# Rows placed between two loads, and a layer norm's scale carried in a column beside the rows: a post-norm decoder layer on one core

## What was changed

SyncE's order becomes, for batch n: transposed x of n+2 and token rows of n, then the placing of batch n-4, then context and expert weights of n. The rows in `x2` and `resid` get one column more (257 floats). It holds the scale of the next layer norm, which GpSimd now works out for each batch in `two_attentions` from the variance and the root that it already has, by four small operations; the placing waits for it and sends it along. In `batch_axis_attention` the first statistics on VectorE and the first root on GpSimd are taken out; ScalarE multiplies each row by its column, without a shift. The hunks left out fit slices to the width of 257, and names of semaphores and tiles.

```diff
@@ -316,13 +316,14 @@
         total = [m.sb(f"total{i}", [P, T]) for i in range(2)]
         total_rec = m.sb("total_rec", [P, T])
         prob_t = m.sb("prob_t", [CTX, T, P])
-        x2 = [m.sb(f"x2_{i}", [P, T, D]) for i in range(2)]
+        x2 = [m.sb(f"x2_{i}", [P, T, D + 1]) for i in range(2)]
 
         s = [m.sb(f"s{i}", [P, T, D]) for i in range(2)]
         stats = [m.sb(f"stats{i}", [P, T, 6]) for i in range(2)]
         mv = [m.sb(f"mv{i}", [P, T, 2]) for i in range(2)]
         var = [m.sb(f"var{i}", [P, T]) for i in range(2)]
         scaled_mean, shift = m.sb("scaled_mean", [P, T]), m.sb("shift", [P, T])
+        own_var = m.sb("own_var", [P, T])
         rstd = [m.sb(f"rstd{i}", [P, T]) for i in range(2)]
 
 
...
@@ -385,12 +386,14 @@
                     sp.dma_start(keep["w2"][:, 2 * k.n:2 * k.n + 2, :], dram["moe_w2_rows"][:, 2 * k.n:2 * k.n + 2, :])\
                       .then_inc(keep["experts_in"], 16)
 
-                def load(k):
+                def load_rows(k):
                     if k.off(2).there:
                         load_x_t(k.off(2))
                     wait(sp, s_ready[0], k.n - 1)
                     sp.dma_start(x_tok[k.par][:, :, :], dram["x_rows"][:, bass.ds(k.n * T, T), :])\
                       .then_inc(x_tok_in[k.par], 16)
+
+                def load_context(k):
                     wait(sp, v_mm, k.n - 1)
                     sp.dma_start(ctx_b[k.par][:, :, :], dram["ctx_t"][:, :, bass.ds(k.n * CTX, CTX)])\
                       .then_inc(ctx_in[k.par], 16)
@@ -399,18 +402,22 @@
                 def place_rows(k):
 
                     sp.wait_ge(x2_ready, k.n + 1)
+                    sp.wait_ge(x2_scale_ready, k.n + 1)
                     for t in range(T):
                         eighths = slice(t * P // T + k.n, (t + 1) * P // T, B)
                         sp.dma_start(resid[eighths, :, :], x2[k.par][:, t, :]).then_inc(x2_out[k.par], 16)
 
-                load(Batch(0, 0))
-                load(Batch(0, 1))
+                for n in range(2):
+                    load_rows(Batch(0, n))
+                    load_context(Batch(0, n))
                 load_later_weights()
-                for n in range(2, B + 3):
+                for n in range(2, B + 4):
                     if n < B:
-                        load(Batch(n // 2, n % 2))
-                    if n >= 3:
-                        place_rows(Batch((n - 3) // 2, (n - 3) % 2))
+                        load_rows(Batch(n // 2, n % 2))
+                    if n >= 4:
+                        place_rows(Batch((n - 4) // 2, n % 2))
+                    if n < B:
+                        load_context(Batch(n // 2, n % 2))
 
             @block.gpsimd
             def _(pool):
@@ -450,8 +457,19 @@
 
                         pool.wait_ge(rstd_ready[1], old.n + 1)
                         nc.gpsimd.tensor_tensor(scaled_mean[:, :], mv[1][:, :, 0], rstd[1][:, :], ALU.mult).then_inc(mean_scaled, 1)
+                        nc.gpsimd.tensor_tensor(own_var[:, :], mv[1][:, :, 1], rstd[1][:, :], ALU.mult).then_inc(own_var_step, 1)
                         wait_apart(pool, mean_scaled, old.n + 1)
                         nc.gpsimd.tensor_scalar(shift[:, :], scaled_mean[:, :], -1.0, None, ALU.mult).then_inc(shift_ready, 1)
+
+                        done = old.n * 3
+                        pool.wait_ge(own_var_step, done + 1)
+                        nc.gpsimd.tensor_tensor(own_var[:, :], own_var[:, :], rstd[1][:, :], ALU.mult).then_inc(own_var_step, 1)
+                        wait_apart(pool, own_var_step, done + 2)
+                        nc.gpsimd.tensor_scalar(own_var[:, :], own_var[:, :], EPS, None, ALU.add).then_inc(own_var_step, 1)
+                        pool.wait_ge(own_var_step, done + 3)
+                        wait(pool, x2_out[old.par], old.turn * T * 16)
+                        nc.gpsimd.tensor_tensor(x2[old.par][:, :, D], own_var[:, :], const["minus_half"][:, 0:T], ALU.pow)\
+                          .then_inc(x2_scale_ready, 1)
 
                 x_low(Batch(0, 0))
                 pipeline(step, plain_repeat(pool))
@@ -510,7 +528,7 @@
                     wait(act, x2_out[k.par], k.turn * T * 16)
                     act.wait_ge(shift_ready, k.n + 1)
                     for t in range(T):
-                        ins = nc.scalar.activation(x2[k.par][:, t, :], s[1][:, t, :], ACT.Identity,
+                        ins = nc.scalar.activation(x2[k.par][:, t, 0:D], s[1][:, t, :], ACT.Identity,
                                                    bias=shift[:, t:t + 1], scale=rstd[1][:, t:t + 1])
                     ins.then_inc(x2_ready, 1)
 
...
@@ -936,14 +952,14 @@
 
                 steps = Steps(pool, s["pool_step"])
 
-                def root(which, g, mv, rstd, shift):
-
-                    wait_apart(pool, s[f"{which}_var"], g + 1)
-                    steps.chain(nc.gpsimd.tensor_scalar(var[:, :], mv[:, :, 1], EPS, None, ALU.add))
-                    wait(pool, s["xh1_ready" if which == "x" else "xh2_ready"], g)
-                    steps.chain(nc.gpsimd.tensor_tensor(rstd[:, :], var[:, :], const["minus_half"][:, :], ALU.pow))
-                    steps.chain(nc.gpsimd.tensor_tensor(mean[:, :], mv[:, :, 0], rstd[:, :], ALU.mult))
-                    nc.gpsimd.tensor_scalar(shift[:, :], mean[:, :], -1.0, None, ALU.mult).then_inc(s[f"{which}_rstd"], 1)
+                def root(g):
+
+                    wait_apart(pool, s["h_var"], g + 1)
+                    steps.chain(nc.gpsimd.tensor_scalar(var[:, :], mv_h[:, :, 1], EPS, None, ALU.add))
+                    wait(pool, s["xh2_ready"], g)
+                    steps.chain(nc.gpsimd.tensor_tensor(rstd_h[:, :], var[:, :], const["minus_half"][:, :], ALU.pow))
+                    steps.chain(nc.gpsimd.tensor_tensor(mean[:, :], mv_h[:, :, 0], rstd_h[:, :], ALU.mult))
+                    nc.gpsimd.tensor_scalar(shift_h[:, :], mean[:, :], -1.0, None, ALU.mult).then_inc(s["h_rstd"], 1)
 
                 def scatter(g, tiles):
                     wait_apart(pool, s["slots_ready"], g + 1)
@@ -952,16 +968,14 @@
                 def residual(g):
                     pool.wait_ge(s["h_ready"], 2 * g + 2)
                     for i in range(2):
-                        rows = resid[:, g * NI + 2 * i:g * NI + 2 * i + 2, :]
+                        rows = resid[:, g * NI + 2 * i:g * NI + 2 * i + 2, 0:D]
                         nc.gpsimd.tensor_tensor(rows, rows, h_rows[:, 2 * i:2 * i + 2, :], ALU.add).then_inc(s["keep_done"], 1)
 
-                for n in range(-2, GROUPS + 2):
-                    if there(n + 2):
-                        root("x", n + 2, mv_x, rstd_x, shift_x)
+                for n in range(1, GROUPS + 2):
                     if there(n - 3) and n < GROUPS:
                         scatter(n - 3, range(0, 3))
                     if there(n - 1):
-                        root("h", n - 1, mv_h, rstd_h, shift_h)
+                        root(n - 1)
                         residual(n - 1)
                     if there(n - 3):
                         scatter(n - 3, range(3 if n < GROUPS else 0, NI))
@@ -970,20 +984,18 @@
             @block.scalar
             def _(act):
                 act.wait_ge(keep["weights_in"], 128)
-
-                def normalise(g, which, rows, out, rstd, shift, ready):
-                    act.wait_ge(s[f"{which}_rstd"], g + 1)
-                    for u in range(NI):
-                        ins = nc.scalar.activation(out[:, u, 0:D], rows(u), ACT.Identity, bias=shift[:, u:u + 1],
-                                                   scale=rstd[:, u:u + 1])
-                    ins.then_inc(ready, 1)
+                for par in range(2):
+                    act.wait_ge(x2_out[par], B // 2 * T * 16)
 
                 def first_rows(g):
 
                     if g >= 1:
                         for c in range(C):
                             bank_of.wait_full(act, "x", g - 1, c)
-                    normalise(g, "x", lambda u: resid[:, g * NI + u, :], xh1, rstd_x, shift_x, s["xh1_ready"])
+                    for u in range(NI):
+                        rows = resid[:, g * NI + u, :]
+                        ins = nc.scalar.activation(xh1[:, u, :], rows[:, 0:D], ACT.Identity, scale=rows[:, D:D + 1])
+                    ins.then_inc(s["xh1_ready"], 1)
 
                 def second_rows(g):
 
@@ -991,7 +1003,11 @@
                     if g >= SENDS:
                         for c in range(C):
                             bank_of.wait_full(act, "h", g - SENDS, c)
-                    normalise(g, "h", lambda u: h_rows[:, u, :], xh2[g % SENDS], rstd_h, shift_h, s["xh2_ready"])
+                    act.wait_ge(s["h_rstd"], g + 1)
+                    for u in range(NI):
+                        ins = nc.scalar.activation(xh2[g % SENDS][:, u, 0:D], h_rows[:, u, :], ACT.Identity,
+                                                   bias=shift_h[:, u:u + 1], scale=rstd_h[:, u:u + 1])
```

(43 more changed lines are left out.)

## What the kernel has to compute

```python
x = _layernorm(x + linear_attention(x))              # elu+1 features, 16 heads
x = _layernorm(x + cross_attention(x, ctx))          # 77 context rows a batch
x = _layernorm(x + ffn(x))

def _layernorm(x, axis=-1, eps=1e-05):
    m = jnp.mean(x, axis=axis, keepdims=True)
    v = jnp.var(x, axis=axis, keepdims=True)
    return (x - m) / jnp.sqrt(v + eps)

def ffn(hidden_states):
    ln1_out = ln(hidden_states, eps=1e-5) * ln1_weight + ln1_bias
    # attention among the 16 batches of one position (causal), 16 heads, 4 key heads
    hidden_after_attn = hidden_states + proj(attention(ln1_out))
    ln2_out = ln(hidden_after_attn) * ln2_weight + ln2_bias
    # 8 experts, the best 2 of each token
    return hidden_after_attn + moe(ln2_out)
```

## Baseline

| | before |
|---|---|
| time, median of 3 runs (lowest, highest) | 838.17 us (837.17, 844.68) |
| profiled execution: time, span | 846.86 us, 844.8 us |
| busy in the span: PE, DVE, ACT, POOL | 639.8, 569.7, 392.6, 305.9 us |
| 200 to 220 us, in the loop over batches: PE, DVE, ACT, POOL busy | 16.73, 15.81, 9.89, 7.34 us of 20 |
| loop over batches | about 65 to 280 us |
| attention over the batch axis, until the last placing in `resid` | about 286 to 473 us |
| L444 on GpSimd: x16, waited for the DMA of `x_tok` | 89.7 us in 14 waits |
| DVE's wait for the DMA of `resid`, at 276 to 286 us | 9.7 us, once |

### Its profile

One profiled execution on the slowest core, in us unless ns is written; L12 is line 12 of the kernel. 1 busy time (PEld: TensorE's weight loads), 2 busy tenths in 40 slices (PEclk: granted clock), 3 DMA queues, 4 the chain that ended last, 5 costly groups with the idle time before them and its releaser, 6 DMA issues. The chain is left out here.

```text
span 844.8 us, 19043 instructions
## 1 busy us (share of the span) xinstructions
PE 639.8 (76%) x5128; PEld 543.7 (64%) x5137; DVE 569.7 (67%) x1917; ACT 392.6 (46%) x922; POOL 305.9 (36%) x407
## 2 busy tenths in 40 slices
PE   4889878888886188988986502999999999999000
PEld 3669767677774066766765401888888888888000
DVE  1257777777675266788886359777777777776672
ACT  1335534445443255665543235555555555554132
POOL 0025343443443201366666652222222222222341
PEclk9889999999997599999996655999999999999555
DMA  5142434334331100011111123122222222221674
GB/s 184 35 142 84 101 98 96 102 87 110 78 95 26 25 1 3 2 40 53 53 53 64 52 102 126 58 75 75 75 75 75 75 75 75 75 73 50 229 245 131
DMA packets 48604, 69.17 MB, mean 82 GB/s; under 512 B 10576, under 2 KB 35280, under 8 KB 48560
## 3 DMA queue, kind: packets, MB, share of 16 engines
q1 hardware_dynamic: 40144, 46.29, 19.7%
q0 software_dynamic: 6480, 17.87, 5.7%
q10 hardware_dynamic: 1936, 4.46, 1.8%
HBM read 40.21 MB, written 24.19 MB: 76 GB/s over the span
## 5 line engine op out<-in xcount | busy, mean ns | idle before, releaser
L1569 POOL DMA_INDIRECT results<-all_w_qkv,ex_home x71 | 67.8, 955 | 203.9 <-DVE all_w_qkv L1709 198.6
L1608 ACT ACTIVATE ex_hid_hi<-ex_p_t 128x256 fp32r<-128x256 f32 x142 | 46.9, 382 | 77.9 <-PE ex_p_t L1765 77.9
L144 PE MATMUL ex_p_y<-ex_w_hi,ex_hid_hi 128*128 x284 | 81.6, 287 | 1.1 <-DVE ex_hid_lo L1701 1.1
L849 POOL DMA_INDIRECT dispatched<-all_xh,all_slot_u x64 | 68.1, 1064 | 35.6 <-issue 16.6
L145 PE MATMUL ex_p_y<-all_w,ex_hid_hi 128*128 x284 | 80.3, 283 | 0.0
L146 PE MATMUL ex_p_y<-ex_w_hi,ex_hid_lo 128*128 x284 | 79.7, 281 | 0.0
L1709 DVE TENSOR_SCALAR all_w_qkv<-ex_p_y,ex_gate 128x256 f32<-128x256 f32 x71 | 34.4, 484 | 50.8 <-PE ex_p_y L146 50.8
L144 PE MATMUL ex_p_h<-ex_w_hi,ex_x_hi 128*128 x142 | 63.1, 444 | 0.5 <-DVE ex_x_lo L1694 0.5
L144 PEld LDWEIGHTS ex_p_y<-ex_w_hi,ex_hid_hi 128*128 128x128 f32 x284 | 53.6, 189 | 13.3 <-issue 10.2
L1595 ACT ACTIVATE ex_xm_t<-ex_p_x,all_ln_b,all_ln_w 128x128 f32<-128x128 f32 x142 | 57.6, 466 | 7.5 <-PE ex_p_x L1746 7.5
L1602 ACT ACTIVATE all_w_proj<-ex_p_h 128x512 f32<-128x512 f32 x71 | 42.5, 598 | 39.0 <-PE ex_p_h L146 39.0
(11 more groups left out here) (244 smaller groups left out, 1852.4 us busy)
## 6 DMA issues: line engine op xcount, KB each, us to landing
ex_xm<-dispatched SPq DMA_DIRECT2D x71, 130.5 KB, 2.1
all_w<-in_moe_w_dram SPq DMA_DIRECT2D x32, 256.0 KB, 3.1
all_w<-results SPq DMA_DIRECT2D x12, 512.0 KB, 7.0
shared_x_t<-in_x_t_dram SPq DMA_DIRECT2D x16, 256.0 KB, 7.1
at_x_tok<-in_x_dram SPq DMA_DIRECT2D x16, 256.0 KB, 7.2
all_resid<-at_x SPq DMA_DIRECT2D x32, 128.0 KB
out_dram<-all_w ACTq DMA_DIRECT2D x6, 512.0 KB
dispatched<-all_tail SPq DMA_DIRECT2D x8, 261.0 KB
```

The costliest lines, as they stand in the source:

```text
L144: nc.tensor.matmul(out, a_hi, b_hi, start=(start and i == 0), stop=False)
L849: nc.gpsimd.indirect_dma_start(out=dram["dispatched"], out_offset=bass.IndirectOffsetOnAxis(ap=keep["slot_u"][g % SENDS][:, u, k:k + 1], a ...
L1569: nc.gpsimd.indirect_dma_start(out=dram["results"], out_offset=bass.IndirectOffsetOnAxis(ap=home[par][:, 0:1], axis=0), in_=ym[par], in_of ...
L1608: nc.scalar.activation(hid_hi[par][:, cs, :], p_t[half], ACT.Copy).then_inc(s["hid_high"], 1)
```

## A guess before measuring

The prediction took a ring through SyncE's queue to bound the first attention stage. From 838.2 us it subtracted 17 for the loop, 3.5 for the seam and 4 for the second stage: 813.7, predicted as 814 us, range 805 to 826.

## Timing with the edit

| | before | changed |
|---|---|---|
| time, median (lowest, highest) | 840.63 us (837.17, 844.68), 4 runs | 798.48 us (796.65, 801.02), 4 runs |
| span of the profiled execution | 844.8 us | 798.5 us |

What follows compares the result with a forecast made beforehand.

Steps and rivals of the forecast that it cites:

- four added operations: GpSimd's scale work per batch: about 1.6 us, off the DMA but just ahead of the first norm's root.
- this ring: First attention stage: placing waits for ScalarE, row load for placing, GpSimd for load, ScalarE for GpSimd; 14.6 us a turn.
- TensorE's floor: Batch loop, ring open: TensorE's own work, 0.84 x 14.6 = 12.2 us a turn, as one next bound.
- The ring of VectorE and GpSimd: Batch loop: next bound beside TensorE, with four more GpSimd operations; together estimated at 12.8 to 13 us a turn.
- The load's landing: Token-row load in the batch loop: out near 209.4, landed by 217 to 218, some 6 us sooner.
- the seam: Before L977, after the batch loop: statistics and root costing 4.1 us go, less 0.6 us for the scale: 3.5 us.
- the second stage: Second attention stage: statistics, 1.9 us a group, mostly fill waits; on VectorE's path in two or three full steps: 4 us.

## Afterwards

### Why the prediction was wrong in size, and right in its cause

**The cause.** The kernel became 42 us faster, 32 us of it because SyncE's queue stopped pacing the batch loop. With the new order of the queue alone, and nothing of the column, the kernel took 807.9 us against 840.0, and a turn of the loop 11.12 us against 14.45. With the column alone (scale, four added operations, no first statistics) and the old order it took 839.7 us. The prediction had read this ring from the trace before: the placing of finished rows waited in the queue for ScalarE, the row load stood behind it, GpSimd waited for the load, and ScalarE's next rows waited for GpSimd. That step held. It was shown from the other side too: with the placing of the same batch as before moved behind the row load of n, but still ahead of the row load of n+1, so that more issues stand between its wait and that load, the kernel took 868.2 us and a turn 16.51 us.

**The step that failed: what bounds the loop once the ring is open.** The prediction put the new turn at 12.8 to 13 us, so 17 us of gain over the loop; it measured 11.32 us, and 34.4 us of gain over eleven turns. Three terms behind it were mis-sized.

- *TensorE's floor, forecast 12.2 us, is 11.05 to 11.12 us.* The trace before held it: the second and third turns of the loop, whose row loads had gone out ahead of the first placing, took 11.05 and 11.06 us with TensorE busy throughout and the same 80 matmul instructions. With the order alone a turn took 11.12 us. The 11.28 us of TensorE that the changed kernel's turns show are more than its work. The prediction instead took a share of busy time (84%) from a stretch of 20 us, which is no whole number of turns, and used it as the work. A whole later turn before, at full clock, had some 11.9 us busy, and the two with a mean granted clock of 0.89 some 13.2 us. Matmuls that follow one another start 0.11 us apart but are shown 0.28 us long, so each pause adds some 0.17 us of busy time that is not work; that the three pauses of such a turn make up some 0.5 us of the 0.85 us between 11.9 and 11.05 is my estimate, not shown. "Perfetto Trace Analysis" of the Trainium skill, section "Identifying the Most-Contended Engine", says that matmul busy time is a bad measure of the distance to the limit, and to use busy time of weight loads (with matmul throughput) in its place. This trace agrees: the weight loads were busy 10.37 us in a turn of 14.44 and 10.27 us in one of 11.27.
- *The ring of VectorE and GpSimd is 11.15 us with the four added operations in it.* The prediction gave it no length of its own, only the 12.8 to 13 us that it and TensorE were to make together. 11.15 us is where the turn stopped when 0.92 us of matmuls were taken away from the changed kernel. Part of what VectorE was busy with before was no work of its own: its operation on q took 1.74 us because GpSimd's addition of 128x512 had started 0.08 us ahead of it. With that addition cut to two columns it took 0.69 us. It takes 0.69 us in the changed kernel too, where VectorE is the first (186.20 against 186.36 us) and GpSimd's operation is the one that grows, from 1.28 to 1.63 us on the mean. So 1.05 us of VectorE's turn was a matter of who came first. It needed no open ring to vanish: with the column alone, at a turn of 14.91 us, VectorE was first as well and took 0.68 us. "SBUF — State Buffer" of the Trainium skill, section "Who interferes with whom", has VectorE instructions with two inputs in SBUF contend with GpSimd instructions that read SBUF, the one that issues first holding off the other; the runs here agree in both directions.
- *The load's landing, forecast at about 8 us (issued near 209.4, landed by 217 to 218), is 4.1 us.* The prediction had GpSimd's use of the load 6 us sooner after the sum; it was 9.3 us (5.8 instead of 15.1). With the older batch placed, but right ahead of the loads, the row load still took 7.8 us to land, and the turn was 12.27 us and the kernel 811.8 us. So what it had waited for in flight was the placing ahead of it. Of the 3.3 us a turn, an older batch in the placing's old position gave 2.2 us, and the new position on top of it 1.15 us. The position alone, without the older batch, cost 2.1 us, so the two are no separate gains.

**The four added operations** were forecast at 1.6 us a turn, in the ring of VectorE and GpSimd. They cost 0.2 us a turn: 11.32 us with them, 11.12 us without. In the old order they cost 0.46 us a turn, 5.1 us over eleven turns, because the placing waited for the scale and one of them stood ahead of the shift. That took back half of what the column gave in the seam and the second stage.

**The seam and the second stage** were forecast at 3.5 and 4 us. The traces show 3.3 and 7.7 us. In the second stage three of the full turns gained 4.3 us together, as forecast; two later ones, which had no first statistics before either, were 3.1 us shorter. Of these 3.1 us, 1.3 us remain against the kernel with the order alone. Their cause was not followed.

**What stays open.** By the medians, order alone (32 us) and column alone (0.3 us) make 32 us, and the two together 42 us. The smaller price of the added operations in the open loop accounts for about 3 us of the difference. The profiled executions do add up: 42.5 us with the order alone and 2.9 us with the column alone, against 46.3 us with both. The 7 us that are left between the medians are about what their intervals leave room for, and no run splits them.

### What to carry to other kernels

A queue that issues loads and stores in one order is an engine with dependences of its own: follow the ring through it, and put a store that waits for the current turn's work behind the loads that the next turn needs. In the changed kernel the placing waits as before, but the row load that the ring needs has already gone out. When a ring is opened, the next bound is not read from busy shares of the stretches that waited. Look for whole turns at full clock that did not wait, such as the second and third of this loop, take the weight loads beside the matmuls, and shorten operations that were stretched only by a neighbour. A saving outside the loop can be paid for inside it: the column gave 7.7 us in the second stage with either order, and its four operations cost 5.1 us in the closed ring and 2.3 us in the open one.

### What the runs showed of the hardware

- A load of 256 KB that was issued behind the placing of 2 x 128 KB and one other load of 256 KB landed in 7.3 to 7.8 us. With four other loads between the placing and it, it still took 7.4 us, and loads of expert weights of 256 KB next behind the placing 6.5 us instead of 2.9 to 3.0. It landed in 4.1 to 4.3 us when the two loads of expert weights were ahead of it and no placing was. The placing writes each batch's rows to every 16th partition; whether that pattern makes it slow was not varied.
- An operation of VectorE on two inputs of 128x512 took 1.74 us when a GpSimd operation had started 0.08 us ahead, and 0.68 to 0.69 us when it was itself the first or the addition was cut to two columns; when VectorE was first, GpSimd's took 1.63 us instead of 1.28.
- In the loop that kept TensorE busy the granted clock stayed at 1.00 in all eleven turns. In the loop before, where TensorE paused for up to 2.2 us at a time and some 2.5 us a turn, it fell in two of eleven turns to a mean of 0.89. Each time the fall came right behind a pause (of 2.02 us in one of them, then 0.56 over the next 3 us), but a pause of 2.15 us in another turn was followed by no fall. With the older batch placed at the old position, where its pauses came to 0.7 us a turn, it stayed at 1.00.
